# Attention of layer 0: softmax one tile deeper, two banks of turned probabilities, one context bank copied by ScalarE, one normalising operation

## The chip, the cores and the metric

The kernel runs on one core of a Trainium2 chip. The metric is the device time of one execution in microseconds (us), as the median of several runs. The core's engines have their own in-order instruction queues and wait for each other through semaphores: TensorE (PE in the profile; PEld is its weight load), VectorE (DVE), ScalarE (ACT), GpSimd (POOL) and SyncE (SP), which issues the DMAs.

## The reference

Two layers, each `x = x + attention(xn) * silu(ffn(xn))` with `xn = layernorm(x)`. All of the change lies in the attention of layer 0 (16 heads of 128, 1024 tokens, window of 128, 64 compressed entries and a sink):

```python
q = apply_rope(rmsnorm(hidden @ Wq + bq, qn_w), pos)           # (B, NH, S, HD), lk the same with Wlk, kn_w
cs = jnp.einsum('bhsd,bcd->bhsc', q, ck) * scale                # 64 compressed entries, masked
sink_s = jnp.einsum('bhsd,hd->bhs', q, sink_k) * scale
attn = jax.nn.softmax(jnp.concatenate([cs, sink_s[..., None]], axis=-1), axis=-1)
ctx_c = jnp.einsum('bhsc,bcd->bhsd', attn[..., :C], cv) + attn[..., C:] * sink_v[None, :, None, :]
ls = jnp.einsum('bhsd,bhtd->bhst', q, lk) * scale               # local window: 0 <= s - t <= 128
lattn = jax.nn.softmax(jnp.where(lmask, ls, -1000000000.0), axis=-1)
ctx_l = jnp.einsum('bhst,bhtd->bhsd', lattn, lv)
merged = 0.5 * (ctx_c + ctx_l)
out = merged.transpose(0, 2, 1, 3).reshape(B, S, NH * HD) @ Wo + bo
```

So each row has two softmaxes, one over up to 256 local columns and one over 65 (64 entries and the sink), and their two contexts are averaged.

## The kernel before

Stages follow one another: layer norm, routing and compressed keys, the experts of layer 0, Attention 0, its output projection, then layer 1. Attention 0 is written for each engine as a loop over heads i, and in it over 8 slots t, one for each tile of 128 tokens. The order on an engine is the order of the calls in its `step`; each part works a fixed number of slots behind (`lagged(i, t, LAG)` gives the head and tile that lie LAG slots back). In slot t:

- TensorE: `project` tile t of head i (six matmuls of 384 columns into one of two banks), `turn` (transpose of roped query and key, lag 1), `scores` (lag 2, two banks), `turn_p` (transposes of the probabilities, lag 4, one bank) and `values` (lag 5, into one of two context banks of four tiles).
- VectorE: `normalise` (lag 3): reciprocal of the two sums, then two `tensor_scalar`, one for 256 and one for 65 columns, each times 0.5; `bias` (L789); in slots 0 and 4 `rope` of a half of the previous head's tiles (L813, L817); `maxima` (lag 2; L823, L824); `copy_ctx` of a finished context bank (L838, twice a head); in slots 4 and 0 `square_sums` (L799 to L805); in slot 6 `lower_weights` (L794).
- ScalarE: `copy_qk` (lag 1), `exps` (lag 2; L901, L903, into one of two buffers PB), `copy_pt` (lag 4; L911, L912), in slots 3 and 7 `square`, in slot 4 `upper_weights`.
- GpSimd: `scale`, twice a head: it waits for `summed`, the semaphore of `square_sums`, does 13 small operations for the inverse root (L76 to L81), scales query and key (L956, twice) and multiplies by the sine table (L963, four times), and then signals `swapped`, for which `rope` waits.

`square_sums` of tiles 0 to 3 of head i stands in slot 4 of step i, its `rope` in slot 0 of step i + 1; `square_sums` of tiles 4 to 7 stands in slot 0 of step i + 1, behind that rope, and its `rope` in slot 4.

Of the kernel before, what the change touches and what calls it, by code (L numbers as in the profile page):

```python
# [14 lines left out]
P = 128  # L15
# [71 lines left out]
def build(nc, din, dout):  # L87
    with ExitStack() as ctx:
        def allocator(stack):
            return lambda name, shape, dt=F32: stack.enter_context(nc.sbuf_tensor(name, shape, dt))  # L90
        sb = allocator(ctx)

        def sem(name):
            return ctx.enter_context(nc.semaphore(name))
# [25 lines left out]
        BR = sb0("BR", [P, 2, QKV])  # L120
        MASKS = sb0("MASKS", [P, T * WIDTH0], BF16)
        MASK0 = MASKS[:].rearrange("p (t n) -> p t n", t=T)
        CW = sb0("CW", [P, KT, 2 * HD0])
        CHK = sb0("CHK", [P, P // RB])
        ENT = sb0("ENT", [P, KT, C0])
        CK = sb0("CK", [P, 2, C0 + 1])
        CV = sb0("CV", [C0 + 1, 2, HD0])
        SKT = sb0("SKT", [P, H0])
# [526 lines left out]
        NRM = sba("NRM", [P, 4, 2, 8])  # L655
        MX = sba("MX", [P, 8, 2])
        LS = sba("LS", [P, 8, 2])
        RS = sba("RS", [P, 8, 2])
        SW = sba("SW", [P, 512])
        PB = sba("PB", [P, 2, WIDTH0])  # L660
        PT0 = sba("PT0", [P, 2, 3 * P])
        projected, biased = sem("projected0"), biased0
        squared, summed, nrm_link, swapped = sem("squared0"), sem("summed0"), sem("norm0_link"), sem("swapped0")
        sum_link = sem("sum0_link")
        rope_link, roped, turned, qkt_ready = sem("rope0_link"), sem("roped0"), sem("turned0"), sem("qkt_ready0")
        sink_k_set, sink_v_set = sem("sink_k_set"), [sem("sink_v_set_even"), sem("sink_v_set_odd")]
        scored, maxed, expd = sem("scored0"), sem("maxed0"), sem("expd0")
# [3 lines left out]
        Q0 = QKT[:, 0, :]  # L671
        K0 = QKT[:, 1, :]

        LAG_TURN, LAG_SCORES, LAG_TURN_P, LAG_VALUES = 1, 2, 4, 5
        B_PJ, B_QK, B_S, B_PT, B_CTX = 0, 2, 3, 5, 6

        def lagged(i, t, lag):

# [5 lines left out]
        with nc.Block() as block:  # L684
# [17 lines left out]
            def _(pe):  # L702
# [77 lines left out]
            def _(dve):  # L780
# [37 lines left out]
                                    ALU.add).then_inc(roped, 1)  # L818

                def maxima(h, t):  # L820
                    s, u = t % 2, T * h + t
                    dve.wait_ge(scored, u + 1)
                    v.tensor_reduce(MX[:, s, 0:1], PS[:, B_S + s, 0:2 * P], AX, ALU.max, negate=True)  # L823
                    v.tensor_reduce(MX[:, s, 1:2], PS[:, B_S + s, 2 * P:WIDTH0], AX, ALU.max,  # L824
                                    negate=True).then_inc(maxed, 1)

                def normalise(h, t):
                    s, u = t % 2, T * h + t
                    dve.wait_ge(expd, u + 1)
                    v.reciprocal(RS[:, s, :], LS[:, s, :]).then_inc(recip_link, 1)  # L830
                    dve.wait_ge(recip_link, u + 1)
                    v.tensor_scalar(PB[:, s, 0:2 * P], PB[:, s, 0:2 * P], RS[:, s, 0:1], 0.5, ALU.mult, ALU.mult)
                    v.tensor_scalar(PB[:, s, 2 * P:WIDTH0], PB[:, s, 2 * P:WIDTH0], RS[:, s, 1:2], 0.5,
                                    ALU.mult, ALU.mult).then_inc(p_ready, 1)

                def copy_ctx(h, f):
                    dve.wait_ge(ctx_done, T * h + 4 * f + 4)
                    v.tensor_copy(CTXT[:, h, f * 512:(f + 1) * 512], PS[:, B_CTX + f, :]).then_inc(ctx_copied, 1)  # L838

                def step(i, p):  # L840
                    for t in range(T):
                        h, u = lagged(i, t, LAG_SCORES + 1)
                        if real(h, H0):
                            normalise(h, u)
                        if real(i, H0):
                            bias(i, p, t)
# [28 lines left out]
            def _(act):  # L875
# [19 lines left out]
                                         ACT.Copy).then_inc(qkt_ready, 1)  # L895

                def exps(h, t):
                    s, u = t % 2, T * h + t
                    act.wait_ge(maxed, u + 1)
                    ge(act, p_turned, u - 1)  # L900
                    nc.scalar.activation(PB[:, s, 0:2 * P], PS[:, B_S + s, 0:2 * P], ACT.Exp, bias=MX[:, s, 0:1],  # L901
                                         accum_out=LS[:, s, 0:1])
                    nc.scalar.activation(PB[:, s, 2 * P:WIDTH0], PS[:, B_S + s, 2 * P:WIDTH0], ACT.Exp,  # L903
                                         bias=MX[:, s, 1:2], accum_out=LS[:, s, 1:2]).then_inc(expd, 1)

                def copy_pt(h, t):
                    s, u = t % 2, T * h + t
                    act.wait_ge(p_turned, u + 1)
                    ge(act, ctx_done, u - 1)
                    lo = 0 if t else P  # L910
                    nc.scalar.activation(PT0[:, s, lo:2 * P], PS[:, B_PT, lo:2 * P], ACT.Copy)  # L911
                    nc.scalar.activation(PT0[0:C0 + 1, s, 2 * P:3 * P], PS[0:C0 + 1, B_PT, 2 * P:3 * P],  # L912
                                         ACT.Copy).then_inc(pt_ready, 1)

                def step(i, p):
                    for t in range(T):
                        h, u = lagged(i, t, LAG_TURN)
                        if real(h, H0):
                            copy_qk(h, u)
                        h, u = lagged(i, t, LAG_SCORES)  # L920
                        if real(h, H0):
                            exps(h, u)
                        h, u = lagged(i, t, LAG_TURN_P)
                        if real(h, H0):
                            copy_pt(h, u)
                        if t == 3 and real(i, H0):
                            square(i, p, 0)
                        if t == 4 and real(i + 1, H0):
                            upper_weights(i + 1, 1 - p)
                        if t == 7 and real(i, H0):  # L930
                            square(i, p, 1)
# [12 lines left out]
            def _(pool):  # L944
# [958 lines left out]
```

## Time and profile before

| | us |
|---|---|
| median of 3 runs (1509.05 to 1512.25) | 1509.17 |
| profiled execution, its time | 1511.39 |
| profiled execution, its span | 1509.7 |
| PE busy in the span | 1390.3 (92%) |
| DVE busy | 988.0 (65%) |
| ACT busy | 660.3 (44%) |
| POOL busy | 464.5 (31%) |

The span runs from the first instruction to the last. Busy shares are means over stages that have different limits, so a stage is read by itself: Attention 0 lies between about 266 and 724 us. A matmul's end is modelled, and a matmul that waits for another counts as busy. In a row `X <- Y` among waits means that X's engine stood idle until Y ended; in brackets behind a row of a timeline stands the idle time before it and what ended it. A row with x2 or x4 covers several instructions one behind the other, with the time from the first's start to the last's end.

### The profile page before, as it was taken

How to read it: one execution, taken by the hardware profiler on the slowest of the kernel's cores; microseconds unless marked ns; L12 is line 12 of the kernel's file. 1: busy time of each engine (PE TensorE's matmuls, PEld its weight loads, DVE VectorE, ACT ScalarE, POOL GpSimd, SP SyncE). 2: the span in 40 equal slices, each digit the busy share in tenths (PEclk: the TensorE clock that was granted, in tenths of full speed). 3: DMA queues.
4: the chain of work that ended last, by engine and by line, in shares of the span. 5: the costliest groups of instructions: out<-in, count | busy, mean ns of one | idle time of the engine just before them, and what ended most of it. 6: DMA issues, size and time to landing. Idle time of an engine off the chain costs nothing.

```text
span 1509.7 us, 25726 instructions
## 1 busy us (share of the span) xinstructions
PE 1390.3 (92%) x7427; PEld 1065.3 (71%) x7427; DVE 988.0 (65%) x2225; ACT 660.3 (44%) x1776; POOL 464.5 (31%) x1097
## 2 busy tenths in 40 slices
PE   4789999699999999998998999999999999999999
PEld 4578888588888888887875656565555565656578
DVE  5535555588888888887356576767576767676511
ACT  2223332355555555555003454554545454545520
POOL 2231311354445544553111222222232323231130
PEclk7889999899999999999998999999999999999999
DMA  5624340110010000100100001010101010101000
GB/s 183 151 77 136 89 115 0 32 32 17 16 31 16 17 30 16 31 0 1 44 4 16 1 15 59 15 32 16 31 15 30 8 38 8 37 8 43 23 22 21
DMA packets 48612, 55.69 MB, mean 37 GB/s; under 512 B 17704, under 2 KB 43264, under 8 KB 48544
## 3 DMA queue, kind: packets, MB, share of 16 engines
q1 hardware_dynamic: 48544, 54.91, 13.1%
q8 instruction: 28, 0.46, 0.1%
q14 instruction: 40, 0.33, 0.1%
HBM read 53.32 MB, written 1.31 MB: 36 GB/s over the span
## 4 chain that ended last, share of the span: by engine, by line
PE 43%; DVE 6%; issue 2%; ACT 1%; POOL 0%; DVEq 0%; ACTq 0%; POOLq 0%
PE PS L1227 14%; PE PS L1240 6%; PE PS L1191 4%; PE PS L1189 4%; PE PS L1205 4%; PE PS L1270 4%; PE PS L1420 4%; PE PS L1263 2%; DVE MN L1443 2%; PE PS L1208 1%; DVE KHL L1475 1%; DVE BIG L1489 1%; PE PS L1321 1%; DVE RAW L1455 1%; DVE BIG L1500 1%
## 5 line engine op out<-in xcount | busy, mean ns | idle before, releaser
L1443 DVE TENSOR_REDUCE MN<-PS 128x1 f32<-128x512 f32 (+3 forms) x384 | 209.4, 553 | 138.6 <-PE PS L1208 92.5
L1661 ACT ACTIVATE PT<-PS 128x512 f32<-128x512 f32 (+3 forms) x384 | 185.6, 490 | 256.7 <-PE PS L1191 253.5
L1227 PE MATMUL PS<-PT,V 128*65 128x512 f32 (+3 forms) x768 | 290.3, 487 | 4.9 <-ACT ROWS L1671 2.9
L1189 PE MATMUL PS<-QH,KHL 128*128 128x512 f32 (+3 forms) x384 | 202.8, 528 | 0.0
L1792 POOL TENSOR_SCALAR_AFFINE_SELECT PT<-PT 128x128 f32<-128x128 f32 x256 | 87.0, 347 | 356.6 <-ACT PT L1661 356.1
L1227 PEld LDWEIGHTS PS<-PT,V 128*65 128x65 f32 x768 | 95.0, 139 | 81.1 <-issue 52.5
L901 ACT ACTIVATE PB<-PS,MX 128x256 f32<-128x256 f32 x128 | 60.9, 476 | 183.3 <-DVE MX L824 183.3
L1205 PE MATMUL PS<-KHL,QH 128*128 128x512 f32 (+3 forms) x384 | 136.2, 356 | 4.9 <-DVE MN L1443 4.7
L1191 PE MATMUL PS<-QL,KH 65*128 65x512 f32 (+3 forms) x384 | 133.4, 348 | 0.0
L1780 POOL TENSOR_TENSOR TMP<-RAW,T 128x160 f32<-128x160 f32 x128 | 67.5, 550 | 162.9 <-DVE RAW L1455 97.9
L606 DVE TENSOR_TENSOR BIG<-BIG 128x512 f32<-128x512 f32 x48 | 39.2, 816 | 99.0 <-ACT BIG L575 90.0
L709 PE MATMUL PS<-WRH,XH 128*128 128x384 f32 x256 | 97.9, 382 | 5.1 <-DVE WRL L794 4.3
L1189 PEld LDWEIGHTS PS<-QH,KHL 128*128 128x128 f32 x384 | 73.4, 191 | 37.1 <-ACT PT L1661 14.3
L1240 PE MATMUL PS<-WR,XNT 128*128 128x384 f32 x256 | 96.5, 502 | 3.1 <-DVE RAW L1455 2.9
L1191 PEld LDWEIGHTS PS<-QL,KH 65*128 65x128 f32 x384 | 73.2, 191 | 30.2 <-issue 14.4
L1685 ACT ACTIVATE QH<-PS 64x512 fp32r<-64x512 f32 x128 | 75.3, 588 | 33.0 <-PE PS L1263 31.2
L575 ACT ACTIVATE BIG<-PS 128x512 f32<-128x512 f32 x48 | 28.7, 598 | 138.6 <-PE PS L542 138.6
L709 PE MATMUL PS<-WRH,XL 128*128 128x384 f32 x256 | 88.0, 344 | 0.0
L709 PE MATMUL PS<-WRL,XH 128*128 128x384 f32 x256 | 87.6, 342 | 0.0
L1205 PEld LDWEIGHTS PS<-KHL,QH 128*128 128x128 f32 x384 | 73.5, 192 | 15.3 <-DVE MN L1443 3.6
L738 PE MATMUL PS<-ID,PB 128*128 128x128 f32 x240 | 50.1, 285 | 29.6 <-ACT PT L912 27.4
L956 POOL TENSOR_TENSOR RAW<-RAW,NRM 128x512 f32<-128x512 f32 x64 | 75.4, 1199 | 2.5
(239 smaller groups left out, 3413.4 us busy)
## 6 DMA issues: line engine op xcount, KB each, us to landing
WR<-in_w SPq DMA_DIRECT2D x24, 384.0 KB, 3.4
ROWS<-reciprocals SPq DMA_DIRECT2D x32, 256.0 KB, 3.5
BIG<-routing_weights SPq DMA_DIRECT2D x16, 384.0 KB, 5.4
BR<-in_b SPq DMA_DIRECT2D x24, 192.0 KB, 3.5
BIG<-routing_weights SPq DMA_DIRECT2D x16, 256.0 KB, 5.0
BIG<-in_gate_t SPq DMA_DIRECT2D x8, 384.0 KB, 5.6
BIG<-in_up_t SPq DMA_DIRECT2D x8, 384.0 KB, 6.2
BIG<-in_down_t SPq DMA_DIRECT2D x8, 384.0 KB, 6.7
```

The lines of the kernel that those rows point to most:

```text
L709: ins = nc.tensor.matmul(PS[:, B_PJ + t % 2, 0:QKV], a[:, k, t * P:(t + 1) * P], w[:, p, k, :], start=(k == 0 and x == 0), stop=(k == KT - ...
L956: ins = g.tensor_tensor(x[:, a], x[:, a], r.rearrange("p (a t) -> p a t", a=2)[:, a, :] .unsqueeze(2).to_broadcast([P, 4, HD0]), ALU.mult)
L1189: nc.tensor.matmul(bank, KHL[:, p, j * P:(j + 1) * P], QH[:, hh, first:first + w], start=True, stop=False)
L1191: ins = nc.tensor.matmul(bank, KH[:, p, j * P:(j + 1) * P], QL[:, hh, first:first + w], start=False, stop=True)
L1205: ins = nc.tensor.matmul(bank, QH[:, hh, t * P:(t + 1) * P], KHL[:, p, first:first + w], start=True, stop=not last)
L1227: ins = nc.tensor.matmul(PS[0:HD1 + 1, B_O, first - half * 512:512], V1[:, p, j, :], PT[:, at:at + w], start=(j == 0), stop=end)
L1240: ins = nc.tensor.matmul(PS[:, bank, 0:QKV], XNT[:, k, t * P:(t + 1) * P], WR1[:, p, k, :], start=(k == 0), stop=(k == KT - 1))
L1443: v.tensor_reduce(dst, PS[:, B_M + c % 2, 0:w], AX, ALU.max, negate=True).then_inc(m_reduced, 1)
L1661: nc.scalar.activation(PT[:, at:at + w], PS[:, B_ST + c % 3, 0:w], ACT.Exp).then_inc(expd, 1)
L1685: nc.scalar.activation(QH[rows, slot, b * 512:b * 512 + 512], PS[0:HD1, B_PJ if b else B_T, :], ACT.Copy).then_inc(q_upper, 1)
L1780: ins = g_.tensor_tensor(y[:, :, 32 * b:32 * b + 32], x[:, :, 32 * (1 - b):32 * (1 - b) + 32], S1T[:, t:t + 1, 32 * b:32 * b + 32].to_broa ...
L1792: g_.affine_select(out=x, in_=x, pattern=[[1, P]], compare_op=ALU.is_ge, fill=zero, base=0, channel_multiplier=-1).then_inc(kept, 1)
```

## The change

It does six things in Attention 0. The probabilities get four buffers of 384 columns (zeroed once by GpSimd) in place of two of 321. `normalise` becomes one `tensor_tensor` over 384 columns with a broadcast operand, behind a reciprocal that writes each factor twice, and takes the tile of lag 4; the 0.5 moves into the context's copy. `turn_p` and `values` work one slot later, with two banks of turned probabilities. The context has one bank. ScalarE copies it, and copies the turned probabilities in one operation, now ahead of `exps`. On VectorE `rope` comes first in its slot, then `bias`, `maxima`, `normalise`. CW and ENT move to a part of memory that is freed after the experts.

```diff
-        RS = sba("RS", [P, 8, 2])
-        PB = sba("PB", [P, 2, WIDTH0])
+        RS = sba("RS", [P, 2, 4])
+        NPB = 4
+        PB = sba("PB", [P, NPB, 3 * P])
...
-        LAG_TURN, LAG_SCORES, LAG_TURN_P, LAG_VALUES = 1, 2, 4, 5
-        B_PJ, B_QK, B_S, B_PT, B_CTX = 0, 2, 3, 5, 6
+        LAG_TURN, LAG_SCORES, LAG_NORMALISE, LAG_TURN_P, LAG_VALUES = 1, 2, 4, 5, 6
+        B_PJ, B_QK, B_S, B_PT, B_CTX = 0, 2, 3, 5, 7
...
                 def turn_p(h, t):
                     pe.wait_ge(p_ready, T * h + t + 1)
-                    ge(pe, pt_ready, T * h + t)
-                    for a in range(0 if t else 1, 2):
-                        nc.tensor.transpose(PS[:, B_PT, a * P:(a + 1) * P], PB[:, t % 2, a * P:(a + 1) * P], ID[:])
-                    nc.tensor.transpose(PS[0:C0 + 1, B_PT, 2 * P:3 * P], PB[:, t % 2, 2 * P:WIDTH0],
-                                        ID[:]).then_inc(p_turned, 1)
+                    ge(pe, pt_ready, T * h + t - 1)
+                    for a in range(0 if t else 1, 3):
+                        ins = nc.tensor.transpose(PS[:, B_PT + t % 2, a * P:(a + 1) * P],
+                                                  PB[:, t % NPB, a * P:(a + 1) * P], ID[:])
+                    ins.then_inc(p_turned, 1)
...
                     if t % 4 == 0:
-                        ge(pe, ctx_copied, 2 * h + t // 4 - 1)
-                    out = PS[:, B_CTX + t // 4, (t % 4) * P:(t % 4 + 1) * P]
+                        ge(pe, ctx_copied, 2 * h + t // 4)
+                    out = PS[:, B_CTX, (t % 4) * P:(t % 4 + 1) * P]
...
                 def normalise(h, t):
                     s, u = t % 2, T * h + t
+                    x = PB[:, t % NPB, :].rearrange("p (a n) -> p a n", a=3)
                     dve.wait_ge(expd, u + 1)
-                    v.reciprocal(RS[:, s, :], LS[:, s, :]).then_inc(recip_link, 1)
+                    v.reciprocal(RS[:, s, :].rearrange("p (a b) -> p a b", a=2),
+                                 LS[:, t % 4, :].unsqueeze(2).to_broadcast([P, 2, 2])).then_inc(recip_link, 1)
                     dve.wait_ge(recip_link, u + 1)
-                    v.tensor_scalar(PB[:, s, 0:2 * P], PB[:, s, 0:2 * P], RS[:, s, 0:1], 0.5, ALU.mult, ALU.mult)
-                    v.tensor_scalar(PB[:, s, 2 * P:WIDTH0], PB[:, s, 2 * P:WIDTH0], RS[:, s, 1:2], 0.5,
-                                    ALU.mult, ALU.mult).then_inc(p_ready, 1)
+                    v.tensor_tensor(x, x, RS[:, s, 0:3].unsqueeze(2).to_broadcast([P, 3, P]),
+                                    ALU.mult).then_inc(p_ready, 1)
...
                 lower_weights(0, 0)
+                dve.wait_ge(pb_set, 1)
...
-                    ge(act, p_turned, u - 1)
+                    ge(act, p_turned, u + 1 - NPB)
...
                     lo = 0 if t else P
-                    nc.scalar.activation(PT0[:, s, lo:2 * P], PS[:, B_PT, lo:2 * P], ACT.Copy)
-                    nc.scalar.activation(PT0[0:C0 + 1, s, 2 * P:3 * P], PS[0:C0 + 1, B_PT, 2 * P:3 * P],
-                                         ACT.Copy).then_inc(pt_ready, 1)
+                    nc.scalar.activation(PT0[:, s, lo:3 * P], PS[:, B_PT + s, lo:3 * P], ACT.Copy).then_inc(pt_ready, 1)
+
+                def copy_ctx(h, f):
+                    act.wait_ge(ctx_done, T * h + 4 * f + 4)
+                    nc.scalar.activation(CTXT[:, bass.ds(h, 1), f * 512:(f + 1) * 512],
+                                         PS[:, B_CTX, :].unsqueeze(1), ACT.Copy, scale=0.5).then_inc(ctx_copied, 1)
...
+                g.memset(PB[:], 0.0).then_inc(pb_set, 1)
```

The order that this gives on two engines is shown here as the built programs have it. On VectorE, slot 0 of a head before: reciprocal and the two `tensor_scalar` of `normalise`, bias, rope, maxima, and the three operations of `square_sums`, whose last signals `summed`.

```order
L830 RECIPROCAL RS<-LS 128x2
L832 TENSOR_SCALAR PB<-PB,RS 128x256
L833 TENSOR_SCALAR PB<-PB,RS 128x65
L789 TENSOR_TENSOR RAW<-PS,BR 128x384
L813 TENSOR_TENSOR ROT<-RAW,TAB 128x1024
L817 TENSOR_TENSOR ROT<-ROT,SW 128x8x64
L823 TENSOR_REDUCE MX<-PS 128x1
L824 TENSOR_REDUCE MX<-PS 128x1
L799 TENSOR_REDUCE NRM<-TMP 128x8
L802 TENSOR_SCALAR NRM<-NRM 128x8
L805 TENSOR_SCALAR NRM<-NRM 128x8
```

The same slot on VectorE now (L814 and L818 are the rope, L790 the bias, L824 and L825 the maxima, L832 and L835 `normalise`, L800 to L806 `square_sums`).

```order
L814 TENSOR_TENSOR ROT<-RAW,TAB 128x1024
L818 TENSOR_TENSOR ROT<-ROT,SW 128x8x64
L790 TENSOR_TENSOR RAW<-PS,BR 128x384
L824 TENSOR_REDUCE MX<-PS 128x1
L825 TENSOR_REDUCE MX<-PS 128x1
L832 RECIPROCAL RS<-LS 128x4
L835 TENSOR_TENSOR PB<-PB,RS 128x384
L800 TENSOR_REDUCE NRM<-TMP 128x8
L803 TENSOR_SCALAR NRM<-NRM 128x8
L806 TENSOR_SCALAR NRM<-NRM 128x8
```

Bias and `normalise` stood ahead of the rope; they stand between the rope and `square_sums` now.

On ScalarE, two slots before, the copy of query and key, the two exponentials, the two copies of the turned probabilities:

```order
L893 ACTIVATE QKT<-PS 128x2x128
L901 ACTIVATE PB,LS<-PS,MX 128x256
L903 ACTIVATE PB,LS<-PS,MX 128x65
L911 ACTIVATE PT<-PS 128x256
L912 ACTIVATE PT<-PS 65x128
L893 ACTIVATE QKT<-PS 128x2x128
```

Two slots on ScalarE now, the second with the copy of the context (L912, written into BIG):

```order
L889 ACTIVATE QKT<-PS 128x2x128
L908 ACTIVATE PT<-PS 128x384
L898 ACTIVATE PB,LS<-PS,MX 128x256
L900 ACTIVATE PB,LS<-PS,MX 128x65
L912 ACTIVATE BIG<-PS 128x512
L889 ACTIVATE QKT<-PS 128x2x128
```

The copy of the turned probabilities moved ahead of the exponentials and is one operation, and the copy of the context came in from VectorE at the head of a slot.

## Rows read from the trace of the kernel before

**Rows 1.** Table by stretches, Attention 0's steady part: length, busy PE, PEld, DVE, ACT, POOL

```profile
298.00:680.00 382.00, 348.68 (x2408) 322.88 (x2408) 324.54 (x855) 215.36 (x854) 191.26 (x546) 1.00 0.07 20
```

**Rows 2.** Waits from 298 to 680 us: total us, times, longest

```profile
ACT PB L901 <- DVE MX L824: 165.2, 112, 2.3
...
POOL NRM L76 <- DVE NRM L805: 159.4, 28, 5.9
...
DVE RS L830 <- ACT PB L903: 50.3, 70, 1.0
```

**Rows 3.** Timeline of VectorE, one head: start, us, engine, line, operation

```profile
625.90 1.22 DVE L813 TENSOR_TENSOR ROT<-RAW,TAB 128x1024 f32<-128x1024 f32 x1
...
629.67 0.17 DVE L805 TENSOR_SCALAR NRM<-NRM 128x8 int32<-128x8 int32 x1
...
629.75 0.16 DVE L830 RECIPROCAL RS<-LS 128x2 f32<-128x2 f32 x1
...
639.87 1.22 DVE L813 TENSOR_TENSOR ROT<-RAW,TAB 128x1024 f32<-128x1024 f32 x1
...
653.13 1.22 DVE L813 TENSOR_TENSOR ROT<-RAW,TAB 128x1024 f32<-128x1024 f32 x1
```

**Rows 4.** Timeline of GpSimd, the same head

```profile
629.92 0.20 POOL L76 TENSOR_TENSOR NRM<-NRM,NC 128x8 f32<-128x8 f32 x1 [5.65 <-DVE NRM L805]
...
633.57 2.75 POOL L956 TENSOR_TENSOR RAW<-RAW,NRM 128x512 f32<-128x512 f32 x2
...
636.40 1.73 POOL L963 TENSOR_TENSOR SW<-RAW,TAB 128x128 f32<-128x128 f32 x4
...
643.89 0.21 POOL L76 TENSOR_TENSOR NRM<-NRM,NC 128x8 f32<-128x8 f32 x1 [5.76 <-DVE NRM L805]
...
649.67 1.71 POOL L963 TENSOR_TENSOR SW<-RAW,TAB 128x128 f32<-128x128 f32 x4
```

**Rows 5.** Timeline of VectorE, two slots with the weights' lower part

```profile
632.32 0.17 DVE L830 RECIPROCAL RS<-LS 128x2 f32<-128x2 f32 x1 [0.33 <-ACT PB L903]
...
632.52 0.36 DVE L832 TENSOR_SCALAR PB<-PB,RS 128x256 f32<-128x256 f32 x1
...
632.95 0.55 DVE L789 TENSOR_TENSOR RAW<-PS,BR 128x384 f32<-128x384 f32 x1
...
633.42 0.41 DVE L823 TENSOR_REDUCE MX<-PS 128x1 f32<-128x256 f32 x1
...
633.88 1.55 DVE L794 TENSOR_TENSOR WRL<-WR,WRH 128x768 fp32r<-128x768 f32 x1
```

**Rows 6.** Timelines of VectorE and GpSimd, start of the stage

```profile
278.66 0.95 DVE L794 TENSOR_TENSOR WRL<-WR,WRH 128x768 fp32r<-128x768 f32 x1
...
278.75 0.93 POOL L80 TENSOR_TENSOR NRM<-NRM,NC 128x8 f32<-128x8 f32 x1
```

**Rows 7.** Timeline of VectorE, routing stage, a tensor_tensor with a broadcast operand

```profile
37.02 0.42 DVE L361 TENSOR_TENSOR BIG<-BIG,SM 128x256 f32<-128x256 f32 x1
```

**Rows 8.** Timeline of VectorE: steady part's first and last rope, stage's end

```profile
298.44 1.22 DVE L813 TENSOR_TENSOR ROT<-RAW,TAB 128x1024 f32<-128x1024 f32 x1
...
680.35 1.21 DVE L813 TENSOR_TENSOR ROT<-RAW,TAB 128x1024 f32<-128x1024 f32 x1
...
705.09 1.21 DVE L813 TENSOR_TENSOR ROT<-RAW,TAB 128x1024 f32<-128x1024 f32 x1
...
722.88 0.69 DVE L838 COPY BIG<-PS 128x512 f32<-128x512 f32 x1 [3.18 <-PE PS L752]
```

**Rows 9.** Timeline of VectorE, reciprocals in the stage's tail

```profile
714.75 0.17 DVE L830 RECIPROCAL RS<-LS 128x2 f32<-128x2 f32 x1 [0.93 <-ACT PB L903]
...
716.86 0.17 DVE L830 RECIPROCAL RS<-LS 128x2 f32<-128x2 f32 x1 [0.93 <-ACT PB L903]
```

**Rows 10.** Timelines of VectorE (first bias) and GpSimd (a memset)

```profile
270.09 0.56 DVE L789 TENSOR_TENSOR RAW<-PS,BR 128x384 f32<-128x384 f32 x1 [1.76 <-PE PS L709]
...
724.01 1.80 POOL L1807 MEMSET KH<- 1x2048 f32 x1
```

More of the change, by code:

```diff
@@ L122, in build @@
         MASK0 = MASKS[:].rearrange("p (t n) -> p t n", t=T)
-        CW = sb0("CW", [P, KT, 2 * HD0])
         CHK = sb0("CHK", [P, P // RB])
-        ENT = sb0("ENT", [P, KT, C0])
         CK = sb0("CK", [P, 2, C0 + 1])
@@ L429, in build @@
         sbm = allocator(moe)
+        CW = sbm("CW", [P, KT, 2 * HD0])
+        ENT = sbm("ENT", [P, KT, C0])
         WGH, WGL = sbm("WGH", [P, 2, KT, QKV], FR), sbm("WGL", [P, 2, KT, QKV], FR)
@@ L663, in build @@
         squared, summed, nrm_link, swapped = sem("squared0"), sem("summed0"), sem("norm0_link"), sem("swapped0")
-        sum_link = sem("sum0_link")
+        sum_link, pb_set = sem("sum0_link"), sem("pb0_set")
         rope_link, roped, turned, qkt_ready = sem("rope0_link"), sem("roped0"), sem("turned0"), sem("qkt_ready0")
@@ L820, in maxima @@
                 def maxima(h, t):
-                    s, u = t % 2, T * h + t
+                    s, u, b = t % 4, T * h + t, B_S + t % 2
                     dve.wait_ge(scored, u + 1)
-                    v.tensor_reduce(MX[:, s, 0:1], PS[:, B_S + s, 0:2 * P], AX, ALU.max, negate=True)
-                    v.tensor_reduce(MX[:, s, 1:2], PS[:, B_S + s, 2 * P:WIDTH0], AX, ALU.max,
+                    v.tensor_reduce(MX[:, s, 0:1], PS[:, b, 0:2 * P], AX, ALU.max, negate=True)
+                    v.tensor_reduce(MX[:, s, 1:2], PS[:, b, 2 * P:WIDTH0], AX, ALU.max,
                                     negate=True).then_inc(maxed, 1)
@@ L828, in normalise @@
                     s, u = t % 2, T * h + t
+                    x = PB[:, t % NPB, :].rearrange("p (a n) -> p a n", a=3)
                     dve.wait_ge(expd, u + 1)
-                    v.reciprocal(RS[:, s, :], LS[:, s, :]).then_inc(recip_link, 1)
+                    v.reciprocal(RS[:, s, :].rearrange("p (a b) -> p a b", a=2),
+                                 LS[:, t % 4, :].unsqueeze(2).to_broadcast([P, 2, 2])).then_inc(recip_link, 1)
                     dve.wait_ge(recip_link, u + 1)
-                    v.tensor_scalar(PB[:, s, 0:2 * P], PB[:, s, 0:2 * P], RS[:, s, 0:1], 0.5, ALU.mult, ALU.mult)
-                    v.tensor_scalar(PB[:, s, 2 * P:WIDTH0], PB[:, s, 2 * P:WIDTH0], RS[:, s, 1:2], 0.5,
-                                    ALU.mult, ALU.mult).then_inc(p_ready, 1)
-                def copy_ctx(h, f):
-                    dve.wait_ge(ctx_done, T * h + 4 * f + 4)
-                    v.tensor_copy(CTXT[:, h, f * 512:(f + 1) * 512], PS[:, B_CTX + f, :]).then_inc(ctx_copied, 1)
+                    v.tensor_tensor(x, x, RS[:, s, 0:3].unsqueeze(2).to_broadcast([P, 3, P]),
+                                    ALU.mult).then_inc(p_ready, 1)
                 def step(i, p):
                     for t in range(T):
[L842 to L846, printed above, removed]
                         if t == 0 and real(i - 1, H0):
@@ L850, in step @@
                             rope(i - 1, 1 - p, 1)
+                        if real(i, H0):
+                            bias(i, p, t)
                         h, u = lagged(i, t, LAG_SCORES)
@@ L853, in step @@
                             maxima(h, u)
-                        h, u = lagged(i, t, LAG_VALUES + 1)
-                        if u % 4 == 3 and real(h, H0):
-                            copy_ctx(h, u // 4)
+                        h, u = lagged(i, t, LAG_NORMALISE)
+                        if real(h, H0):
+                            normalise(h, u)
                         if t == 4 and real(i, H0):
@@ L897, in exps @@
                 def exps(h, t):
-                    s, u = t % 2, T * h + t
+                    s, u, b = t % 4, T * h + t, B_S + t % 2
+                    x = PB[:, t % NPB, :]
                     act.wait_ge(maxed, u + 1)
-                    ge(act, p_turned, u - 1)
-                    nc.scalar.activation(PB[:, s, 0:2 * P], PS[:, B_S + s, 0:2 * P], ACT.Exp, bias=MX[:, s, 0:1],
+                    ge(act, p_turned, u + 1 - NPB)
+                    nc.scalar.activation(x[:, 0:2 * P], PS[:, b, 0:2 * P], ACT.Exp, bias=MX[:, s, 0:1],
                                          accum_out=LS[:, s, 0:1])
-                    nc.scalar.activation(PB[:, s, 2 * P:WIDTH0], PS[:, B_S + s, 2 * P:WIDTH0], ACT.Exp,
+                    nc.scalar.activation(x[:, 2 * P:WIDTH0], PS[:, b, 2 * P:WIDTH0], ACT.Exp,
                                          bias=MX[:, s, 1:2], accum_out=LS[:, s, 1:2]).then_inc(expd, 1)
@@ L910, in copy_pt @@
                     lo = 0 if t else P
-                    nc.scalar.activation(PT0[:, s, lo:2 * P], PS[:, B_PT, lo:2 * P], ACT.Copy)
-                    nc.scalar.activation(PT0[0:C0 + 1, s, 2 * P:3 * P], PS[0:C0 + 1, B_PT, 2 * P:3 * P],
-                                         ACT.Copy).then_inc(pt_ready, 1)
+                    nc.scalar.activation(PT0[:, s, lo:3 * P], PS[:, B_PT + s, lo:3 * P], ACT.Copy).then_inc(pt_ready, 1)
[3 more added lines that the diff above has]
+                                         PS[:, B_CTX, :].unsqueeze(1), ACT.Copy, scale=0.5).then_inc(ctx_copied, 1)
                 def step(i, p):
                     for t in range(T):
+                        h, u = lagged(i, t, LAG_VALUES + 1)
+                        if u % 4 == 3 and real(h, H0):
+                            copy_ctx(h, u // 4)
                         h, u = lagged(i, t, LAG_TURN)
@@ L919, in step @@
                             copy_qk(h, u)
+                        h, u = lagged(i, t, LAG_TURN_P)
+                        if real(h, H0):
+                            copy_pt(h, u)
                         h, u = lagged(i, t, LAG_SCORES)
@@ L922, in step @@
                             exps(h, u)
-                        h, u = lagged(i, t, LAG_TURN_P)
-                        if real(h, H0):
-                            copy_pt(h, u)
                         if t == 3 and real(i, H0):
```

## The prediction

> **What bounds the kernel now.** I read the table by stretches first, then who waits for whom in the steady part of Attention 0, then VectorE's and GpSimd's timelines over one head. The steady part is 298 to 680 us: TensorE is busy 348.68 of 382.00 us, VectorE 324.54, ScalarE 215.36, GpSimd 191.26 [rows 1]. No engine is full, so something goes round. The waits show it: GpSimd waits 159.4 us, 28 times, for VectorE's `summed` (L805), VectorE 50.3 us for ScalarE's exponentials, ScalarE 165.2 us for the maxima [rows 2].
>
> Call half a head, four slots of the tile loop, a *half*. Each half holds one loop of two engines. VectorE's `rope` starts (call it R), later in that slot `square_sums` ends and releases GpSimd, which runs `scale` and releases the next `rope`. VectorE is in order, so `square_sums` can't pass `rope`. In the rows: R at 625.90, GpSimd starts at 629.92, 4.02 later [rows 3, 4]. It ends at 636.40 + 1.73 = 638.13, a stretch of 8.21; the next R is at 639.87, so GpSimd's answer lies 1.74 unused. The next half: start 643.89, end 651.38 (7.49), R at 653.13, unused 1.75. So the halves are 13.97 and 13.26, a head 27.23; the mean of the 28 halves from 298.44 to 680.35 is 13.64 [rows 8]. What VectorE does in those 1.74 us is the softmax: `normalise` waits for exponentials of the maxima just taken, four times in a half. That wait goes with the change, and GpSimd's answer is late next.
>
> **The change, part by part.**
>
> *Waits removed.* `normalise` now takes the tile whose exponentials ended two slots earlier, `copy_ctx` leaves VectorE, and `rope` stands first in its slot. VectorE's own work between GpSimd's start and the next R becomes three slots of bias 0.47, maxima 0.46, reciprocal 0.20 and normalise 0.47, plus `lower_weights` (0.95 alone) in one half: 4.8 to 5.8 us, below 7.49. So R follows GpSimd at once: minus 1.74 a half, with 0.03 for the semaphore, an estimate (GpSimd starts 0.08 after L805's end, 629.67 + 0.17, so at most 0.05 more).
>
> *Work put into the loop.* Between `rope` and `square_sums` now also stand the bias and a whole `normalise`. Bias, start to next start: 632.95 to 633.42, 0.47. Reciprocal to its user: 632.32 to 632.52, 0.20 [rows 5]. The new multiply of 384 elements: a 128x256 `tensor_tensor` with a broadcast operand took 0.42 [rows 7], the 384-element bias 0.55 [rows 5]; I take 0.55, of which 0.47 till the next start, as for the bias. Sum 1.14, so R to GpSimd's start grows from 4.02 to 5.16.
>
> *What the multiply does to GpSimd.* This term decides. Now: `normalise` is two `tensor_scalar`, one at 632.52 in the midst of GpSimd's 13 small operations, and these still take 633.57 - 629.92 = 3.65, exactly as in the other half's pattern: no delay [rows 4, 5]. But `lower_weights` (L794), a `tensor_tensor` with two SBUF operands, blocks GpSimd and is blocked: started 0.09 ahead of a small GpSimd operation, it stretched that from 0.20 to 0.93, so GpSimd was held to 0.13 before L794's end [rows 6]. In the steady half L794 took 1.55 in place of 0.95 and GpSimd's two L956 and the way to L963 are 0.70 longer than in the half without it: 636.40 - 629.92 = 6.48 against 649.67 - 643.89 = 5.78 [rows 4, 5]. The new `normalise` is of L794's kind: two operands from SBUF, 0.55 long, so it should hold GpSimd for 0.55 - 0.13 = 0.42. Three of the four in a half fall into GpSimd's stretch. VectorE goes on 0.17 before GpSimd's start S (629.75 against 629.92), so the first multiply starts at S - 0.17 + 0.47 + 0.46 + 0.20 = S + 0.96. GpSimd's small operations start every 3.65 / 13 = 0.28; the one due at S + 1.12 waits until S + 1.38: 0.25. The second multiply, one slot of 1.60 later, at S + 2.56, holds the one due at 2.78 till 2.98: 0.20. The third comes late in the half, since its bias and maxima wait for TensorE, and meets L956 or L963: L794 cost 0.70 there for a hold of 0.82, so 0.42 costs about 0.30. Together 0.75. In the half with L794, that now follows the second multiply at S + 3.03 and holds the small operation due at 3.26 till 3.85: 0.59, for the 0.70 it costs now. So GpSimd: 7.49 + 0.75 = 8.24, and 8.21 + 0.75 - 0.11 = 8.85.
>
> The Trainium skill speaks to this ("SBUF — State Buffer", section "Who interferes with whom"): `tensor_tensor` with both inputs in SBUF contends with a GpSimd instruction that reads SBUF, and whichever issues first keeps the shared pair for the whole instruction. Rows 6 agree but for the last 0.13. By the rule a multiply would hold 0.55, at most 0.13 more, three times a half: up to 0.39 x 28 = 11 us on top, about 1523.
>
> *Sum.* Halves: 5.16 + 8.24 + 0.03 = 13.43 (now 13.26) and 5.16 + 8.85 + 0.03 = 14.04 (now 13.97). A head is 27.47 in place of 27.23; 14 heads give +3.4.
>
> *The last two halves*, 680.35 to 705.09, take 24.74 [rows 8]. By the same sum 13.43 and, without the bias in the last, 12.96: 26.39, +1.6. *The tail*, 705.09 to 722.88 + 0.69, is 18.48. Its slots are 2.11 (714.75 to 716.86) [rows 9], each a chain of maxima, exponentials and normalise that the greater depth takes apart; one slot of transposes and values is added. Between no gain and eight slots at a slot shortened by the 0.93 wait of its reciprocal, less one slot of 2.11: 0 to -5.3. I take -1.5, near the end of no gain, since TensorE's own work fills most of a slot.
>
> *At no cost.* GpSimd's `memset` of 1536 columns: 1.80 for 2048 [rows 10] gives 1.35, before VectorE's first bias, which waits 1.76 for TensorE anyway; uncovered it would cost 1.35 once. The context copy on ScalarE: 0.69 at most, as on VectorE [rows 8], twice a head, paid from ScalarE's 165.2 us of waiting; TensorE's `values` of tiles 4 and 0 may wait for it, up to 0.69 a half, which TensorE's idle 33.3 us / 28 = 1.19 a half still holds. The two copies of turned probabilities become one, so ScalarE gains back about as much. The third transpose of 128 columns in place of 65 has the same moving side. Queues behind `normalise` and `rope`: bias, for which TensorE has two banks, and GpSimd. Two tensors that move in memory cost nothing.
>
> Net: 3.4 + 1.6 - 1.5 = +3.5; the first half's head start, not worked out, I take as -0.5. The profiled execution is 1511.39, 2.2 above the median of 1509.17; +3 makes 1514.4 there and **1512** beside the median. This case's own range: the phase of each small-operation hit may give 0.14 to 0.42, so about ±0.2 a half, ±6: 1506 to 1518.
>
> **Rivals.**
>
> *The multiply hardly holds GpSimd.* Then only the waits go and 1.14 comes: 12.68 and 13.40 a half, 1.15 a head, -16; with the last two halves near +0.1 and the tail -1.5: 1492. For it: today's `tensor_scalar` passes unseen [rows 4, 5], and a broadcast operand of one column may need the port less. Against: rows 6.
>
> *TensorE becomes the bound.* All its idle time in the stretch goes: -33, 1476. For it: every wait that TensorE has now is on softmax or rope. Against: the loop can't be shorter than 5.16 + 7.49 even with nothing in GpSimd's way, 25.4 a head, so at most -26 in the 14 heads.
>
> *Every hit falls badly (slower).* Place: GpSimd's small operations. If each multiply starts just ahead of one, it costs 0.42, three times 1.26, and L794 0.82 for 0.70: 13.94 and 14.78 a half, +1.5 a head, +21, with the edges +22: 1531. The place decides from a mean cost of 0.19 a multiply on: a half gains 1.74 - 0.03 - 1.14 = 0.57 without it, and three multiplies pay it back. For it: VectorE and GpSimd start from the same release, so a bad phase repeats in all heads. Against: the phases worked out above.
>
> **How the numbers follow.** Forecast case 0.66, the first rival 0.20, TensorE as bound 0.02, the bad phases 0.10, and 0.02 that hidden waits make it a wash. A difference within 0.2% (3 us) can't be told from none. The forecast case splits 0.06 faster, 0.27 within, 0.33 slower; the first rival 0.18 and 0.02. Faster: 0.06 + 0.18 + 0.02 = 0.26. Slower: 0.33 + 0.10 = 0.43. Within: 0.31. The range takes the forecast's, more than half of the first rival (1492 to 1500, as TensorE's waits fill in) and half of the last: 1494 to 1521.
>
> **What would show it.** VectorE's wait for exponentials (L830 now) gone; `rope` within 0.1 us of L963's end in nearly all halves, its wait for GpSimd then some 1 to 3 us a half; GpSimd's first small operation about 5.2 after R; some small operations of 0.4 to 0.9 in place of 0.20; GpSimd's stretch above 8. If small operations keep 0.20 and the stretch 7.5, the first rival holds. If `rope` doesn't follow L963, the loop isn't the bound and this prediction is wrong altogether.

## The result, and the profile after

The changed kernel takes 1516.38 us (median of 10 runs, 1513.29 to 1517.56), the kernel before 1511.83 (10 runs on the same chips): a ratio of 1.0031 with a 95% interval of 1.0022 to 1.0041. It is slower, by a little. The profiled executions differ by 1516.67 - 1511.39 = 5.3 us. In what follows R is the start of a `rope`, and GpSimd's stretch runs from its first small operation to the end of its last sine multiply.

The table by stretches and the waits from 298 to 680 us, to be read against [rows 1, 2]:

```profile
298.00:680.00 382.00, 349.92 (x2396) 320.13 (x2397) 299.50 (x714) 224.01 (x767) 207.20 (x544) 1.00 0.07 20
```

```profile
POOL NRM L76 <- DVE NRM L806: 144.9, 28, 5.3
ACT PB L898 <- DVE MX L825: 101.7, 56, 3.4
DVE ROT L814 <- POOL SW L966: 47.2, 28, 2.8
...
PE PS L739 <- DVE PB L835: 13.1, 35, 0.7
```

VectorE's 50.3 us for exponentials have left the list. In their place stand 47.2 us, in all 28 halves, in which `rope` (L814) waits for GpSimd's sine multiplies (L966). VectorE does 25 us less than before in this stretch, GpSimd 16 us more.

One head on VectorE, against [rows 3] (L832 and L835 are `normalise`, L806 releases GpSimd, L795 is `lower_weights`):

```profile
626.22 1.23 DVE L814 TENSOR_TENSOR ROT<-RAW,TAB 128x1024 f32<-128x1024 f32 x1 [1.60 <-POOL SW L966]
...
631.15 0.17 DVE L806 TENSOR_SCALAR NRM<-NRM 128x8 int32<-128x8 int32 x1
...
632.39 0.56 DVE L835 TENSOR_TENSOR PB<-PB,RS 128x384 f32<-128x384 f32 x1
...
634.00 0.56 DVE L835 TENSOR_TENSOR PB<-PB,RS 128x384 f32<-128x384 f32 x1
634.48 0.95 DVE L795 TENSOR_TENSOR WRL<-WR,WRH 128x768 fp32r<-128x768 f32 x1
...
637.22 1.35 DVE L835 TENSOR_TENSOR PB<-PB,RS 128x384 f32<-128x384 f32 x1
...
640.18 1.23 DVE L814 TENSOR_TENSOR ROT<-RAW,TAB 128x1024 f32<-128x1024 f32 x1 [1.60 <-POOL SW L966]
...
653.52 1.22 DVE L814 TENSOR_TENSOR ROT<-RAW,TAB 128x1024 f32<-128x1024 f32 x1 [1.60 <-POOL SW L966]
```

GpSimd in the same head, against [rows 4]:

```profile
631.40 0.20 POOL L76 TENSOR_TENSOR NRM<-NRM,NC 128x8 f32<-128x8 f32 x1 [5.09 <-DVE NRM L806]
...
632.52 0.49 POOL L81 TENSOR_TENSOR NRM<-NRM 128x8 f32<-128x8 f32 x1
...
634.20 0.42 POOL L78 TENSOR_TENSOR NRM<-NRM 128x8 f32<-128x8 f32 x1
634.69 0.80 POOL L79 TENSOR_TENSOR NRM<-NRM 128x8 f32<-128x8 f32 x1
...
636.13 2.04 POOL L959 TENSOR_TENSOR RAW<-RAW,NRM 128x512 f32<-128x512 f32 x2
638.24 1.90 POOL L966 TENSOR_TENSOR SW<-RAW,TAB 128x128 f32<-128x128 f32 x4
...
645.36 0.21 POOL L76 TENSOR_TENSOR NRM<-NRM,NC 128x8 f32<-128x8 f32 x1 [5.21 <-DVE NRM L806]
...
649.47 2.04 POOL L959 TENSOR_TENSOR RAW<-RAW,NRM 128x512 f32<-128x512 f32 x2
651.59 1.91 POOL L966 TENSOR_TENSOR SW<-RAW,TAB 128x128 f32<-128x128 f32 x4
```

From `rope` to GpSimd's start it is 631.40 - 626.22 = 5.18 (4.02 before). The stretch of GpSimd is 8.74 and 8.14 (8.21 and 7.49 before), and over all 28 halves `rope` starts 0.02 to 0.15 after its end. GpSimd's three small operations of 0.42 to 0.80 in place of 0.20 lie under two multiplies and `lower_weights`; the multiply of 1.35 is itself kept waiting by the scaling (L959). The halves are 13.96 and 13.34 here.

Where the 5.2 us of span went (1514.9 - 1509.7): what lies ahead of Attention 0 -0.6, Attention 0 itself +2.9 (458.4 from its first projection to the first matmul of the output projection, 455.5 before), the unchanged stages behind it +2.9. The medians differ by 4.6, so about two thirds of that can be placed in Attention 0.

### The profile page after: what moved, and what is told of

It is laid out like the page before. It is cut to its first block, busy times and chain, and to the rows that moved or that the text cites. A ratio compares the mean times of both kernels' runs of the same rounds, so it can differ in the third digit from the quotient of the medians.

```text
span 1514.9 us, 25500 instructions
## 1 busy us (share of the span) xinstructions
PE 1397.9 (92%) x7427; PEld 1067.2 (70%) x7427; DVE 961.7 (63%) x2065; ACT 671.5 (44%) x1680; POOL 484.7 (32%) x1098
## 4 chain that ended last, share of the span: by engine, by line
PE 43%; DVE 6%; issue 2%; ACT 1%; POOL 0%; DVEq 0%; ACTq 0%; POOLq 0%
PE PS L1231 14%; PE PS L1244 6%; PE PS L1195 4%; PE PS L1193 4%; PE PS L1209 4%; PE PS L1274 4%; PE PS L1424 4%; PE PS L1267 2%; DVE MN L1447 2%; PE PS L1212 1%; DVE KHL L1479 1%; DVE BIG L1493 1%; DVE RAW L1459 1%; DVE BIG L1504 1%; PE PS L1325 0%
## 5 line engine op out<-in xcount | busy, mean ns | idle before, releaser
L606 DVE TENSOR_TENSOR BIG<-BIG 128x512 f32<-128x512 f32 x48 | 43.1, 897 | 97.6 <-ACT BIG L575 88.7
L790 DVE TENSOR_TENSOR RAW<-PS,BR 128x384 f32<-128x384 f32 x128 | 70.8, 554 | 26.9 <-PE PS L710 26.3
L835 DVE TENSOR_TENSOR PB<-PB,RS 128x384 f32<-128x384 f32 x128 | 83.5, 652 | 4.4
L1209 PEld LDWEIGHTS PS<-KHL,QH 128*128 128x128 f32 x384 | 74.3, 194 | 15.5 <-DVE MN L1447 3.7
```

The source lines that it names most:

```text
L790: v.tensor_tensor(RAW[:, p, t, :], PS[:, B_PJ + t % 2, 0:QKV], BR[:, p, :], ALU.add).then_inc(biased, 1)
L835: v.tensor_tensor(x, x, RS[:, s, 0:3].unsqueeze(2).to_broadcast([P, 3, P]), ALU.mult).then_inc(p_ready, 1)
L1209: ins = nc.tensor.matmul(bank, QH[:, hh, t * P:(t + 1) * P], KHL[:, p, first:first + w], start=True, stop=not last)
```

## The experiments

The theory: the two-engine loop of `rope`, `square_sums` and GpSimd sets the halves, and the multiply of two SBUF operands lengthens it from both ends. Kernel times are compared with runs of the kernel before on the same chip (1512.66 us beside runs 1 to 4, 1511.18 beside runs 5 to 7). The edits are shortened; `...` marks what is left out.

**1. Two tensor_scalar again, everything else as changed**

```diff
-                    v.tensor_tensor(x, x, RS[:, s, 0:3].unsqueeze(2).to_broadcast([P, 3, P]),
+                    y = PB[:, t % NPB, :]
+                    v.tensor_scalar(y[:, 0:2 * P], y[:, 0:2 * P], RS[:, s, 0:1], None, ALU.mult)
+                    v.tensor_scalar(y[:, 2 * P:WIDTH0], y[:, 2 * P:WIDTH0], RS[:, s, 2:3], None,
                                     ALU.mult).then_inc(p_ready, 1)
```

> Only `normalise` is undone: two tensor_scalar (256 and 65 columns, one SBUF tensor each) in place of the tensor_tensor of 384; depth, banks, copies and order stay as changed. Theory (the multiply holds GpSimd): GpSimd's small operations are 0.20 again beside normalise, its stretch falls from 8.15 and 8.74 to about 7.5 and 8.1 to 8.2; the way from rope to GpSimd's start stays near 5.1; halves 12.65 and 13.3, 1.45 less a head, about 22 us less than the changed kernel, ratio to before 0.988. Rival (GpSimd is slower because VectorE is busier beside it, whatever it runs): the stretch stays above 8, ratio 1.003.

Measured: 1497.24 us, ratio 0.9903 (0.9886 to 0.9919), a little above the 0.988 expected. GpSimd's timeline:

```profile
629.87 0.21 POOL L76 TENSOR_TENSOR NRM<-NRM,NC 128x8 f32<-128x8 f32 x1 [5.17 <-DVE NRM L806]
...
633.57 2.04 POOL L961 TENSOR_TENSOR RAW<-RAW,NRM 128x512 f32<-128x512 f32 x2
635.69 1.76 POOL L968 TENSOR_TENSOR SW<-RAW,TAB 128x128 f32<-128x128 f32 x4
```

The small operations take 3.70 here where the changed kernel had 4.12, the stretch 7.58 where it had 8.15 (7.59 to 7.86 in the other halves of this kind); with `lower_weights` it is 8.25 for 8.74. From R to GpSimd's start it is 5.14 in place of 5.18, so all but 0.08 of the gain, 1.1 us a head, is GpSimd's. `rope` still starts 0.03 to 0.15 after GpSimd's last operation in every half: the loop is the bound here too. One form of one instruction turns a gain of 1% into a loss.

**2. square_sums directly behind rope, the multiply stays**

```diff
                             rope(i - 1, 1 - p, 1)
+                        if t == 0 and real(i - 1, H0):
+                            square_sums(i - 1, 1 - p, 1)
+                        if t == 4 and real(i, H0):
+                            square_sums(i, p, 0)
                         if real(i, H0):
                             bias(i, p, t)
...
                             normalise(h, u)
-                        if t == 4 and real(i, H0):
-                            square_sums(i, p, 0)
...
-                        if t == 0 and real(i - 1, H0):
-                            square_sums(i - 1, 1 - p, 1)
```

> The changed kernel with `square_sums` directly behind `rope`, ahead of bias, maxima and normalise; the multiply stays. Theory (the loop rope, square_sums, scale, rope is the bound): the way from rope to GpSimd's start falls from 5.18 to 3.57; all four multiplies of a half now meet GpSimd, so its stretch grows by 0.2 to 0.4, to 8.4 and 9.0; halves 12.0 and 12.6, 24.6 a head, some 39 us less than the changed kernel, ratio to before 0.977, unless TensorE (8 slots of 3.03 less what the first tile saves, 23.7 a head) has waits of its own. Rival (the loop is not the bound): rope waits longer for nothing, ratio 1.003.

Measured: 1484.43 us, ratio 0.9819 (0.9802 to 0.9835). Its waits from 298 to 680 us:

```profile
POOL NRM L76 <- DVE NRM L806: 125.2, 30, 4.4
...
DVE RAW L790 <- PE PS L710: 25.7, 42, 0.8
PE PS L739 <- DVE PB L835: 22.2, 30, 2.0
...
DVE ROT L814 <- POOL SW L966: 1.6, 1, 1.6
```

VectorE's `rope` and GpSimd in one half, the kind that has `lower_weights`:

```profile
602.33 1.22 DVE L814 TENSOR_TENSOR ROT<-RAW,TAB 128x1024 f32<-128x1024 f32 x1
...
605.89 0.20 POOL L76 TENSOR_TENSOR NRM<-NRM,NC 128x8 f32<-128x8 f32 x1 [4.40 <-DVE NRM L806]
...
612.14 2.61 POOL L966 TENSOR_TENSOR SW<-RAW,TAB 128x128 f32<-128x128 f32 x4
...
615.13 1.22 DVE L814 TENSOR_TENSOR ROT<-RAW,TAB 128x1024 f32<-128x1024 f32 x1
```

R to GpSimd's start is 3.57, GpSimd's stretch still 8.06 and 8.86, and its answer now lies 0.4 to 1.0 unused: `rope`'s wait is gone. A head is 25.46, not the 24.6 expected, since the loop no longer sets it. The waits that are left lie between TensorE and VectorE: bias waits for the projection, the transposes for the probabilities.

**3. Both**

> Both edits: two tensor_scalar and square_sums behind rope. Theory: the loop would allow 3.57 + 7.5 and 3.57 + 8.2, 23.0 a head with the semaphores, so it is no longer the bound and TensorE is: rope no longer follows GpSimd's end at once, a head is 23.8 to 24.6, ratio to before 0.968 to 0.975. Rival (the multiply's hold costs nothing once the loop is short): no better than with square_sums moved alone.

Measured: 1474.60 us, ratio 0.9757 (0.9741 to 0.9773), 2.4% under the kernel before and just outside the 0.968 to 0.975 expected. The halves are 12.2 to 12.6 but for the first, a head 24.85 for the 23.8 to 24.6 expected, and the table by stretches shows TensorE at 365 of 382 us:

```profile
298.00:680.00 382.00, 365.09 (x2635) 348.44 (x2634) 325.32 (x916) 250.59 (x857) 205.92 (x584) 1.00 0.07 20
```

The two gains don't add up: alone they are worth 1.3% and 2.1% against the changed kernel, together 2.7%. After run 1 alone the loop is still the bound, after run 2 alone it is not, so a shorter stretch of GpSimd has little left to give there. What the 0.6% beyond run 2 comes from, and whether TensorE at 365 of 382 us is the bound, isn't shown.

**4. One more multiply in the slots behind GpSimd's start**

```diff
                             normalise(h, u)
+                        if t % 4 in (1, 2) and real(i, H0):
+                            v.tensor_tensor(BR[:, p, :], BR[:, p, :], BR[:, p, :], ALU.max).then_inc(extra, 1)
+                            dve.wait_ge(extra, 4 * i + (1, 2, 5, 6).index(t) + 1)
```

> The changed kernel with one more tensor_tensor of 128x384 with two SBUF operands (the bias row, maximum with itself, which changes no value) behind normalise in slots 1, 2, 5 and 6. Theory (port): VectorE stands idle 1.6 to 2.7 us before rope, so its own time is free, but each one delays a small GpSimd operation by 0.14 to 0.42: the stretch grows by about 0.55 a half, 1.1 a head, ratio to before 1.014. Rival (only VectorE's time counts): within 2 us of the changed kernel, 1.003 to 1.004.

Measured: 1536.93 us, ratio 1.0161 (1.0138 to 1.0184). The stretch is 8.76 and 9.69, 0.61 and 0.95 longer than in the changed kernel, where 0.55 was expected (the stretches without `lower_weights` lie between 8.53 and 8.85). VectorE (`normalise`'s multiply, then the extra one) and the small operations of GpSimd under each:

```profile
637.11 0.56 DVE L835 TENSOR_TENSOR PB<-PB,RS 128x384 f32<-128x384 f32 x1
637.58 0.56 DVE L853 TENSOR_TENSOR BR<-BR 128x384 f32<-128x384 f32 x1
```

```profile
637.10 0.62 POOL L79 TENSOR_TENSOR NRM<-NRM 128x8 f32<-128x8 f32 x1
637.80 0.39 POOL L80 TENSOR_TENSOR NRM<-NRM,NC 128x8 f32<-128x8 f32 x1
```

**5. The control: a reduction with one SBUF operand in the same slots** (the edit against run 4)

```diff
-                            v.tensor_tensor(BR[:, p, :], BR[:, p, :], BR[:, p, :], ALU.max).then_inc(extra, 1)
+                            v.tensor_reduce(MX[:, 7, 0:1], BR[:, p, :], AX, ALU.max).then_inc(extra, 1)
```

> The changed kernel with one VectorE reduction of 384 columns of the same SBUF tensor behind normalise, in the same four slots in which the run before had a multiply of 384 columns (result unused). If GpSimd was held by the second SBUF operand of the multiply: GpSimd's stretch stays at 8.15 and 8.74 us (give or take 0.15 from moved phases), VectorE's 0.4 us more per instruction lie in its 1.6 us wait for GpSimd, ratio to the kernel before 1.001 to 1.006. Rival (VectorE's time itself, or any second reader, costs): as with the multiply, ratio about 1.016.

Measured: 1522.19 us, ratio 1.0068 (1.0056 to 1.0081), just above the theory's 1.006 and far from the rival's 1.016. VectorE and GpSimd under the first reduction of a half:

```profile
636.51 0.55 DVE L853 TENSOR_REDUCE MX<-BR 128x1 f32<-128x384 f32 x1
...
639.47 1.69 DVE L795 TENSOR_TENSOR WRL<-WR,WRH 128x768 fp32r<-128x768 f32 x1
```

```profile
636.73 0.20 POOL L78 TENSOR_TENSOR NRM<-NRM 128x8 f32<-128x8 f32 x1
637.01 0.20 POOL L79 TENSOR_TENSOR NRM<-NRM 128x8 f32<-128x8 f32 x1
...
639.30 2.75 POOL L962 TENSOR_TENSOR RAW<-RAW,NRM 128x512 f32<-128x512 f32 x2
```

The operations beneath it keep their 0.20; the extra multiply of the same length made them 0.39. From 298 to 680 us 70 of GpSimd's small operations last over 0.3 in the changed kernel, 118 in run 4 and 55 here, so the reductions add none. The stretch still grew, to 8.28 and 9.10, but not under the reduction: VectorE runs later, so `lower_weights` now meets the scaling (2.75 in place of 2.04) and no small operation. The ±0.15 that I had allowed for moved phases was enough for the half without `lower_weights` (8.28 for 8.15) and too little for the other (9.10 for 8.74).

**6. The kernel before, with tensor_tensor in normalise**

```diff
-                    v.tensor_scalar(PB[:, s, 0:2 * P], PB[:, s, 0:2 * P], RS[:, s, 0:1], 0.5, ALU.mult, ALU.mult)
...
+                    v.tensor_tensor(PB[:, s, 0:2 * P], PB[:, s, 0:2 * P], RS[:, s, 0:1].to_broadcast([P, 2 * P]),
+                                    ALU.mult)
```

(the same for the 65 columns; the 0.5 in the context's copy)

> The kernel before, in which the two tensor_scalar of normalise are two tensor_tensor with a broadcast column (256 and 65 columns), and the factor 0.5 moves into VectorE's copy of the context. Theory: GpSimd is held as in the changed kernel, its stretch grows from 8.21 and 7.49 us by 0.3 to 0.7 each, and that is paid from the 1.74 us in which its answer lay unused: ratio 0.999 to 1.004. Rival (a hold always reaches the time): 28 to 30 halves by about 0.5, ratio about 1.010.

Measured: 1521.84 us, ratio 1.0061 (1.0048 to 1.0074): outside the 0.999 to 1.004 that I expected. The hold was hidden, as the theory had it: GpSimd's stretch grew by only 0.2 (0.3 to 0.7 expected), to 8.41 and 7.70, and its answer still lies 1.83 unused. But VectorE's own way through `normalise` is on the path there:

```profile
625.98 0.43 DVE L832 TENSOR_TENSOR PB<-PB,RS 128x256 f32<-128x256 f32 x1
626.33 0.23 DVE L834 TENSOR_TENSOR PB<-PB,RS 128x65 f32<-128x65 f32 x1
626.48 0.54 DVE L789 TENSOR_TENSOR RAW<-PS,BR 128x384 f32<-128x384 f32 x1
```

From the first operation to the bias 0.50, against 632.95 - 632.52 = 0.43 in [rows 5]. Over the four slots of a half that is 0.05 to 0.11 each, 0.29 and 0.31 in all, and the halves grew by 0.30 (14.27 and 13.55). So the price was VectorE's time in a chain bound by softmax, not the hold on GpSimd.

**7. The kernel before, with square_sums directly behind rope**

The edit of run 2, ahead of the maxima.

> The kernel before with square_sums directly behind rope, ahead of the maxima. R to GpSimd's start shrinks from 4.02 to about 3.57 us in either theory. Theory (softmax sets the halves there, and GpSimd's answer waits 1.74 us): nothing is gained, and the maxima of that slot come 1.7 us later, so that normalise waits for its exponentials up to 0.9 us more in each half: ratio 1.002 to 1.020, I take 1.012. Rival (the loop of rope and GpSimd sets the halves there too): 30 halves by 0.45, ratio 0.991.

Measured: 1562.16 us, ratio 1.0330 (1.0315 to 1.0345). The direction is the theory's, the size beyond its range. VectorE:

```profile
636.35 1.21 DVE L799 TENSOR_REDUCE NRM<-TMP 128x8 f32<-128x1024 f32 x1
...
637.90 0.42 DVE L823 TENSOR_REDUCE MX<-PS 128x1 f32<-128x256 f32 x1
638.24 0.22 DVE L824 TENSOR_REDUCE MX<-PS 128x1 f32<-128x65 f32 x1
639.39 0.17 DVE L830 RECIPROCAL RS<-LS 128x2 f32<-128x2 f32 x1 [0.93 <-ACT PB L903]
```

The maxima start 1.55 later, and the exponentials they release are now waited for (0.93); before, `square_sums` lay over that wait, and the reciprocal followed it without a gap [rows 3]. A mean half is 15.37 instead of 13.64: 1.7, a little more than the delay. GpSimd's answer lies 3.3 to 4.5 unused in nearly all halves.

Part of the 1.7 goes with TensorE's clock. From 298 to 680 us its granted clock is 0.94, in the kernel before 1.00. Two halves with `lower_weights` (behind the window stands the half's length; the third number from the end is the granted clock):

```profile
634.49:650.07 15.58, 13.55 (x87) 12.79 (x86) 12.81 (x32) 8.13 (x32) 7.28 (x19) 0.89 0.13 37
...
665.08:680.25 15.17, 12.58 (x90) 11.70 (x89) 12.68 (x33) 7.90 (x32) 7.23 (x19) 1.00 0.10 35
```

In 14 of the 28 halves the clock stands at 0.5 (1.2 GHz) for 3.4 us or more, and these last 15.5 to 15.7 (the first 16.45); the other 14, at 1.00, last 14.9 to 15.2, 1.4 longer than before. Whether the clock itself or TensorE's waits that go with it cost the difference isn't shown; with 0.5 less in each of the 14 halves the kernel would, as an estimate, still be 2.9% slower than before ((1562.16 - 7) / 1511.18). The edit that takes 2.1% off the changed kernel puts 3.3% on the old one: the deeper softmax is what makes it payable.

## Why the prediction came out as it did

The time, 1516.38, lies in the range and 4.4 above the value given; the case that was forecast is the one that happened, and it fell a little to the slower side of the 0.2%. Of the 4.4, 2.7 are the kernel before, whose median was 1509.17 over three runs and is 1511.83 over ten. The forecast step was +3, the measured one +4.6. For Attention 0 alone +3.0 was forecast and +2.9 came, and that is partly luck: the halves came out 1.6 lower and the tail 1.6 higher than their terms.

- *Waits removed, a new one in their place*: right. The exponentials' wait went, and `rope` follows GpSimd's last operation in all halves.
- *R to GpSimd's start 5.16*: 5.18.
- *The multiply holds GpSimd, 0.75 a half*: right in kind (runs 1, 4, 5), slightly large. Without `lower_weights` the small operations grew by 4.12 - 3.65 = 0.47 (0.45 forecast for the two hits) and the sine multiplies by 1.91 - 1.71 = 0.20 (0.30 forecast). Stretches of 8.24 and 8.85 were forecast, 8.15 and 8.74 came. Run 1 gives the rival "hardly holds" its time, 1497 for a forecast of 1492: that case's sum was sound, for the instruction that the change took out.
- *Halves*: 28 of them take 383.74 us (from 297.08 to 680.82), 27.41 a head for a forecast of 27.47. The step over before is +1.8 and not +3.4: nearly half of the miss is that I set one head, 27.23, against the forecast where the mean of before was 27.28.
- *Last two halves*: 26.48, +1.7 for a forecast of +1.6. *First half*: 11.53 for 12.32, -0.8 for a guess of -0.5.
- *The tail, -1.5*: the term that was mis-sized. It came out at +0.14 (18.62 from the last `rope` to the end of the last context copy). TensorE's first transposes of the roped tiles, and the same one slot on:

```profile
709.30 0.69 PE L719 MATMUL PS<-ID,ROT 128*128 128x128 f32 x2 [3.43 <-DVE ROT L818]
...
712.73 0.39 PE L719 MATMUL PS<-ID,ROT 128*128 128x128 f32 x2
```

TensorE had run dry 3.43 us before them, and the granted clock of the tail is 0.91. The nine profiles divide cleanly; the length is from the last `rope` to the output projection:

| kernel | TensorE idle before those transposes | granted clock of the tail | tail |
|---|---|---|---|
| before | 1.01 | 1.00 | 18.81 |
| run 7 | 1.02 | 1.00 | 18.82 |
| run 6 | 1.06 | 1.00 | 19.03 |
| run 3 | 0.58 | 1.00 | 17.63 |
| run 2 | 2.14 | 1.00 | 17.67 |
| run 1 | 2.49 | 0.91 | 19.20 |
| after | 3.43 | 0.91 | 18.92 |
| run 5 | 3.43 | 0.91 | 19.05 |
| run 4 | 3.44 | 0.91 | 19.24 |

With the clock at 1.00 the deeper tail is 1.14 and 1.18 shorter than before (runs 2 and 3), near the 1.5 forecast; the deeper tails at 0.91 are 1.3 to 1.6 longer than those two. That the idle time causes the lower clock is what the order of the table suggests; no run kept TensorE busy there to show it.

- *What lies behind Attention 0*: not foreseen, +2.9 of the profile's 5.2. From the first matmul of the output projection to the end of the final matmuls (L1424) the nine profiles take 782.7 to 785.6 us with the same code. Its first stretches, after and before:

```profile
726.20:845.80 119.60, 109.03 (x495) 85.68 (x496) 60.99 (x175) 22.70 (x43) 16.63 (x30) 0.94 0.08 21
845.80:905.80 60.00, 58.29 (x250) 34.56 (x249) 40.87 (x84) 27.91 (x55) 14.84 (x37) 0.97 0.04 10
```

```profile
723.90:842.20 118.30, 107.68 (x495) 84.92 (x496) 60.41 (x175) 22.58 (x43) 16.42 (x30) 0.96 0.08 21
842.20:902.20 60.00, 58.29 (x258) 34.87 (x257) 41.71 (x86) 28.10 (x57) 15.04 (x38) 1.00 0.04 10
```

Same work, granted clock 0.94 and 0.97 against 0.96 and 1.00. Runs 6 and 7, with the old structure, take 785.0 and 784.8 there, run 5, with the new one, 783.4: it doesn't follow the change. The profiled kernel before was the quickest of the nine and the profiled changed kernel the slowest, so two profiles of one execution each can't settle 3 us in this kernel. The part of the medians' 4.6 that lies neither in the halves nor in the tail stays open.

## What to carry to other kernels

Taking a wait away pays only down to the next thing that goes round: here 1.74 us a half, against 1.16 put between two engines' hand-overs and about 0.6 by which one engine's instruction held the other. Work that an in-order engine does not owe to the loop belongs behind the operation that releases the partner (run 2), and that same order can cost 3% where another chain is the bound (run 7), so read which wait would end last once the edit is in. An edit that saves an instruction can lose to two instructions of a kind that holds the other engine less (run 1).

## What the runs showed of the hardware that was not expected

- The `tensor_tensor` of 384 columns from SBUF makes a GpSimd operation of 0.20 last 0.39 to 0.62, until about 0.14 before the multiply's recorded end (632.39 + 0.56 = 632.95; the operation issued at 632.52 ends at 633.01, and 0.20 ahead of that is 632.81). Two `tensor_scalar` of 256 and 65 columns in its place leave the small operations at 0.20 to 0.36 (run 1, those under `lower_weights` apart), though beside the long scaling they are stretched themselves: 0.45 each in run 1, 0.78 and 1.03 in run 7, where 0.35 and 0.25 are usual. The Trainium skill ("SBUF — State Buffer", section "Who interferes with whom") says that an instruction with two SBUF inputs contends with GpSimd's reads and that a `tensor_reduce` never does on this chip; runs 4 and 5 agree, 0.39 to 0.62 against 0.20, but for the last 0.14, which the rule's whole instruction doesn't leave.
- The hold works the other way too: a multiply that meets the scaling lasts 1.35 instead of 0.56 (637.22), and one in run 6 1.07 instead of 0.43. The kernel before pays in the same place: its `tensor_scalar` lasts 0.94 instead of 0.36 (635.54).
